# Decoder layer on eight cores: four weight roundings move from GpSimd to VectorE, and the step orders are rewritten

### Which function is being tuned?

```python
# x: (16, 256, 512), ctx: (16, 256, 128); 2 sequences a core
phi_q, phi_k = elu(x @ Wq.T + bq) + 1, elu(x @ Wk.T + bk) + 1     # "K", "Q"
kv_sum = cumsum(phi_k * (x @ Wv.T + bv), axis=1)                  # "V", the scans
x = layernorm(x + (phi_q * kv_sum * 32**-0.5) @ Wo.T + bo)        # "O"
x = layernorm(x + cross_attention(x, ctx, ctx))   # 32 query heads of 16, 8 key heads
# feed forward, fwht = Walsh-Hadamard transform of the last axis
xq = act_quant_8bit(fwht(x))
h = silu(xq @ ternary(w_gate).T) * (xq @ ternary(w_up).T)         # 512 -> 2048
x = layernorm(x + act_quant_8bit(fwht(h)) @ ternary(w_down).T)    # 2048 -> 512
# ternary(w) = clip(round(w / s), -1, 1) * s, s = mean(|w|)
```

### What does the change do?

Four of the eight raw quarters of gate and up, the gate's, are rounded on VectorE (`t_quarter.0.*`); the up and down quarters stay on GpSimd. The semaphore `rounded` becomes one for each matrix. ScalarE computes one Exp of a 128x1 tile ahead of its first step. All six order strings change, with the PSUM slots and the filler matmuls of TensorE. The first parts of the strings, to about the second tile, are shown; behind them the same steps stand in a similar order. The down tail of TensorE now ends with `c_dn` of tile 3 instead of tile 2.

```diff
@@ orders @@
-            "sp": """l_xT.0@0 l_k.0@0 l_ctx@0 l_k.1@0 l_v@0 l_k.2@0 l_xT.1@1 l_xT.1@0 l_q@0 l_ctx@1 l_xT.0@1 l_k.3@0 l_ff.0.0@0
-                l_ff.0.1@0 l_ff.0.2@0 l_ff.0.3@0 l_bo@0 l_o@0 l_ff.1.0@0 l_x@0 l_ff.1.1@0 l_ff.1.2@0 l_ff.1.3@0
-                x_stack.0@0 x_stack.1@0 x_stack.2@0 x_stack.0@1 l_x@1 x_stack.1@1 x_stack.2@1 t_load.2.0@0
...
+            "sp": """l_k.0@0 l_xT.0@0 l_k.2@0 l_xT.0@1 l_k.3@0 l_k.1@0 l_v@0 l_xT.1@0 l_q@0 l_ff.0.0@0 l_ff.0.2@0 l_ff.0.1@0 l_ctx@0
+                l_ff.0.3@0 l_xT.1@1 l_ff.1.0@0 l_o@0 l_bo@0 l_x@0 l_ff.1.1@0 l_ff.1.2@0 l_ff.1.3@0 l_had@0 l_x@1
+                l_ctx@1 x_stack.0@0 x_stack.1@0 x_stack.2@0 x_stack.0@1 x_stack.1@1 x_stack.2@1 t_load.2.0@0
...
-            "pe": """x_k.0@0/0 x_k.1@0 x_v.0@0/2 x_v.1@0 x_v.2@0 x_kst@0/3 x_k.2@0 x_q.0@0/1 x_k.3@0 x_q.1@0 x_q.2@0 x_q.3@0 x_v.3@0
-                x_k.0@1/0 x_v.0@1/3 x_k.1@1 t_sum.0@0/8 x_k.2@1 x_k.3@1 x_v.1@1 x_o@0/7 x_o@1/6 x_split@0/7
-                x_v.2@1 x_v.3@1 x_q.0@1/2 x_split@1/5 t_sum.1@0/11 x_q.1@1 x_q.2@1 s_max.0@0/3 s_max.1@0/1
-                s_max.2@0/0 x_q.3@1 x_kst@1/1 s_max.3@0/0/5 s_max.4@0/3 s_max.5@0/1 x_o@2/8 s_max.0@1/0/2
...
+            "pe": """x_k.0@0/3 x_k.0@1/1 x_k.1@1 x_k.1@0 x_k.2@0 x_v.0@0/2 x_k.3@0 x_v.1@0 x_v.2@0 x_v.3@0 x_q.0@0/3 x_q.1@0 x_q.2@0
+                x_q.3@0 x_k.2@1 t_sum.0@0/5 x_k.3@1 x_v.0@1/3 x_o@0/5 x_o@1/7 x_v.1@1 x_split@0/8 x_v.2@1
+                x_v.3@1 x_kst@0/0 x_split@1/8 x_q.0@1/1 t_sum.1@0/9 x_q.1@1 x_q.2@1 s_max.0@0/0 s_max.1@0/2
+                s_max.2@0/3 x_q.3@1 s_max.3@0/0 s_max.4@0/3/7 s_max.5@0/2/8 s_max.6@0/0 s_max.7@0/1/14
...
-            "dve": """x_k.3@0 x_v.3@0 t_abs.0@0 t_sum.0@0 x_sum@0 x_q.3@0 x_ctx@0 x_o@0 x_norm@0 x_o@1 x_split@0 x_norm@1 x_k.3@1
-                x_q2@0 x_v.3@1 t_abs.1@0 t_sum.1@0 x_split@1 x_sum@1 x_q2@1 s_max.0@0 s_max.1@0 s_max.2@0
-                x_q.3@1 x_ctx@1 s_max.3@0 s_max.4@0 s_max.5@0 x_o@2 s_max.6@0 s_max.7@0 s_max.0@1 x_norm@2 x_o@3
...
+            "dve": """x_k.3@0 x_v.3@0 x_sum@0 t_abs.0@0 x_q.3@0 t_sum.0@0 t_quarter.0.0@0 x_ctx@0 t_quarter.0.1@0 t_quarter.0.2@0
+                x_k.3@1 x_o@0 x_norm@0 x_o@1 x_split@0 t_quarter.0.3@0 x_norm@1 x_q2@0 x_v.3@1 t_abs.1@0 x_sum@1
+                t_sum.1@0 x_split@1 x_q2@1 s_max.0@0 s_max.1@0 s_max.2@0 s_max.3@0 x_q.3@1 s_max.4@0 x_ctx@1
+                s_max.5@0 s_max.6@0 s_max.7@0 x_o@2 s_mT@0 s_max.0@1 s_max.1@1 x_norm@2 x_o@3 s_max.2@1 x_norm@3
...
-            "pool": """x_prep@0 x_prep@1 t_quarter.0.0@0 t_quarter.0.1@0 t_quarter.0.2@0 x_bo@0 x_bo@1 x_o@0 s_copy@0 x_o@1
-                t_quarter.0.3@0 t_quarter.1.0@0 t_quarter.1.1@0 t_quarter.1.2@0 x_bo@2 x_bo@3 t_quarter.1.3@0
-                x_o@2 s_copy@1 x_o@3 t_quarter.2.0@0 t_quarter.2.1@0 t_quarter.2.2@0 t_quarter.2.3@0 d_ln@0
...
+            "pool": """x_prep@0 s_copy@0 x_bo@0 x_o@0 x_bo@1 x_o@1 t_quarter.1.0@0 t_quarter.1.1@0 t_quarter.1.2@0 t_quarter.1.3@0
+                x_bo@2 x_prep@1 x_o@2 x_bo@3 x_o@3 t_quarter.2.0@0 t_quarter.2.1@0 t_quarter.2.2@0 s_copy@1
+                t_quarter.2.3@0 d_ln@0 d_ln@1 d_ln@2 c_dn@0 d_ln@3 c_dn@1 c_dn@2 c_dn@3""",
@@ semaphores @@
-        rounded = sem("rounded")
+        rounded = [sem(f"rounded{m}") for m in range(3)]
@@ ScalarE, ahead of its steps @@
             act.wait_ge(consts_set, CONSTS)
+            exp(warm[:, :], neg_half[:, 0:1])
@@ ScalarE, t_sign @@
-                    act.wait_ge(rounded, QUARTERS * m + k + 1)
+                    act.wait_ge(rounded[m], k + 1)
@@ VectorE @@
+                def t_quarter(self, n, m, k):
+                    dve.wait_ge(inverse_made, m + 1)
+                    nc.vector.tensor_scalar(quarter(m, k), quarter(m, k), winv[:, m:m + 1], MAGIC, ALU.mult, ALU.add)\
+                        .then_inc(rounded[m], 1)
```

More of the change, by code:

```diff
@@ L89, in decoder_layer @@
         neg_half = sb("neg_half", [P, LT])
+        warm = sb("warm", [P, 1])
         w_mem = sb("w_mem", [P, 4, DC * D])
@@ L169, in decoder_layer @@
         orders = {
-            "sp": """l_xT.0@0 l_k.0@0 l_ctx@0 l_k.1@0 l_v@0 l_k.2@0 l_xT.1@1 l_xT.1@0 l_q@0 l_ctx@1 l_xT.0@1 l_k.3@0 l_ff.0.0@0
-                l_ff.0.1@0 l_ff.0.2@0 l_ff.0.3@0 l_bo@0 l_o@0 l_ff.1.0@0 l_x@0 l_ff.1.1@0 l_ff.1.2@0 l_ff.1.3@0
-                x_stack.0@0 x_stack.1@0 x_stack.2@0 x_stack.0@1 l_x@1 x_stack.1@1 x_stack.2@1 t_load.2.0@0
-                t_load.2.1@0 t_load.2.2@0 t_load.2.3@0 s_mT@0 x_stack.0@2 x_stack.1@2 x_stack.2@2 s_mT@1
-                x_stack.0@3 l_had@0 x_stack.1@3 x_stack.2@3 s_mT@2 s_mT@3 c_store@1 c_store@0 c_store@3
-                c_store@2""",
@@ L229, in decoder_layer @@
-            "pool": """x_prep@0 x_prep@1 t_quarter.0.0@0 t_quarter.0.1@0 t_quarter.0.2@0 x_bo@0 x_bo@1 x_o@0 s_copy@0 x_o@1
-                t_quarter.0.3@0 t_quarter.1.0@0 t_quarter.1.1@0 t_quarter.1.2@0 x_bo@2 x_bo@3 t_quarter.1.3@0
-                x_o@2 s_copy@1 x_o@3 t_quarter.2.0@0 t_quarter.2.1@0 t_quarter.2.2@0 t_quarter.2.3@0 d_ln@0
-                d_ln@1 d_ln@2 c_dn@0 d_ln@3 c_dn@1 c_dn@3 c_dn@2""",
+            "sp": """l_k.0@0 l_xT.0@0 l_k.2@0 l_xT.0@1 l_k.3@0 l_k.1@0 l_v@0 l_xT.1@0 l_q@0 l_ff.0.0@0 l_ff.0.2@0 l_ff.0.1@0 l_ctx@0
+                l_ff.0.3@0 l_xT.1@1 l_ff.1.0@0 l_o@0 l_bo@0 l_x@0 l_ff.1.1@0 l_ff.1.2@0 l_ff.1.3@0 l_had@0 l_x@1
+                l_ctx@1 x_stack.0@0 x_stack.1@0 x_stack.2@0 x_stack.0@1 x_stack.1@1 x_stack.2@1 t_load.2.0@0
+                t_load.2.1@0 t_load.2.2@0 s_mT@0 t_load.2.3@0 x_stack.0@2 x_stack.1@2 x_stack.2@2 x_stack.0@3
+                x_stack.1@3 s_mT@1 x_stack.2@3 s_mT@2 s_mT@3 c_store@1 c_store@0 c_store@3 c_store@2""",
@@ new lines, in decoder_layer @@
+            "pe": """x_k.0@0/3 x_k.0@1/1 x_k.1@1 x_k.1@0 x_k.2@0 x_v.0@0/2 x_k.3@0 x_v.1@0 x_v.2@0 x_v.3@0 x_q.0@0/3 x_q.1@0 x_q.2@0
+                x_q.3@0 x_k.2@1 t_sum.0@0/5 x_k.3@1 x_v.0@1/3 x_o@0/5 x_o@1/7 x_v.1@1 x_split@0/8 x_v.2@1
+                x_v.3@1 x_kst@0/0 x_split@1/8 x_q.0@1/1 t_sum.1@0/9 x_q.1@1 x_q.2@1 s_max.0@0/0 s_max.1@0/2
+                s_max.2@0/3 x_q.3@1 s_max.3@0/0 s_max.4@0/3/7 s_max.5@0/2/8 s_max.6@0/0 s_max.7@0/1/14
+                x_o@2/10/14 s_max.0@1/1 s_mT@0/9 s_max.1@1/0 x_o@3/8 s_max.2@1/0 s_scores.0@0/1 x_split@2/11/2
+                s_scores.1@0/2 x_kst@1/1 s_max.3@1/0 s_scores.2@0/2 s_pv.0@0/10/2 s_max.4@1/1 s_max.5@1/3
+                s_max.6@1/0 s_max.7@1/2 s_scores.3@0/1/1 x_split@3/11/7 s_pv.1@0/10 s_scores.4@0/0 t_sum.2@0/7
+                s_max.0@2/2 s_scores.5@0/1 s_max.1@2/0 s_max.2@2/3 s_mT@1/9 s_pv.2@0/8 s_max.3@2/1/2
+                s_scores.6@0/3 s_max.4@2/0 s_scores.7@0/2 s_max.5@2/3 s_max.6@2/1 s_pv.3@0/9/9 s_max.7@2/0
+                s_out@0/3 s_scores.0@1/1 s_max.0@3/2/2 s_scores.1@1/3 s_max.1@3/0/4 s_scores.2@1/1
+                s_scores.3@1/2/4 s_mT@2/11 s_pv.0@1/10 s_scores.4@1/1 s_scores.5@1/0 s_max.2@3/2 s_pv.1@1/11
+                s_scores.6@1/1 s_max.3@3/0 d_hT@0/10 s_max.4@3/2 s_scores.7@1/1 d_hx@0/10 s_scores.0@2/0
+                s_pv.2@1/7 s_pv.3@1/11 s_max.5@3/0 d_qx@0/10 s_out@1/1 s_scores.1@2/2 s_scores.2@2/0
+                c_gate.0@0/3 s_max.6@3/1 c_up.0@0/0 c_gate.1@0/2 c_up.1@0/3 d_hT@1/9 s_max.7@3/0 s_scores.3@2/1
+                d_hx@1/8 s_pv.0@2/10 s_scores.4@2/0/11 s_pv.1@2/11 s_mT@3/8 d_qx@1/9 s_scores.5@2/0
+                s_scores.6@2/1 c_gate.0@1/2 c_up.0@1/0 s_pv.2@2/10 c_gate.1@1/1 s_scores.7@2/0 c_up.1@1/2
+                c_dT.0@0/3 c_dT.0@1/1 c_dT.1@0/2 s_scores.0@3/3 c_H.0@0/1/1 c_H.1@0/2 c_dT.1@1/0 c_Z.0@1/3
+                c_Z.1@1/0 s_pv.3@2/8 c_q.0@0/1 s_out@2/3 c_zT.0@1/2 c_q.1@0/0 c_zT.1@1/3 s_scores.1@3/2
+                c_H.0@1/1 s_scores.2@3/3 c_H.1@1/2 s_scores.3@3/3 c_dn.0@0/5 c_dn.1@0 s_scores.4@3/1
+                s_scores.5@3/3 s_pv.0@3/9 s_pv.1@3/4 s_scores.6@3/3 s_scores.7@3/1 s_pv.2@3/9 c_q.0@1/0 d_hT@2/8
+                c_q.1@1/3 s_pv.3@3/5 d_hx@2/7 s_out@3/0 c_dn.0@1/11 d_qx@2/7 c_dn.1@1 c_gate.0@2/2 c_up.0@2/3/4
+                d_hT@3/4 c_gate.1@2/1 d_hx@3/10 c_up.1@2/2 d_qx@3/4 c_gate.0@3/1 c_up.0@3/2 c_gate.1@3/1
+                c_up.1@3/0 c_dT.0@3/1 c_dT.1@3/0 c_Z.0@3/1/1 c_Z.1@3/0 c_dT.0@2/3/1 c_dT.1@2/2 c_zT.0@3/1
+                c_H.0@2/3 c_H.1@2/1 c_zT.1@3/2 c_H.0@3/0 c_H.1@3/2 c_q.0@2/1 c_q.1@2/3 c_dn.0@2/6 c_dn.1@2
+                c_q.0@3/0 c_q.1@3/2/6 c_dn.0@3/7 c_dn.1@3""",
@@ new lines, in decoder_layer @@
+            "act": """t_abs.0.0@0 x_k.3@0 t_abs.0.1@0 t_abs.0.2@0 t_abs.0.3@0 x_q.3@0 t_abs.1.0@0 t_sign.0.0@0 x_k.3@1 t_sign.0.1@0
+                t_sign.0.2@0 t_abs.1.1@0 x_split@0 t_abs.1.2@0 x_q1@0 t_abs.1.3@0 x_split@1 t_sign.0.3@0 x_kst@0
+                x_q1@1 t_sign.1.0@0 t_sign.1.1@0 x_q.3@1 t_sign.1.2@0 t_sign.1.3@0 t_abs.2.0@0 s_mT@0
+                t_abs.2.1@0 t_abs.2.2@0 s_scores.0@0 x_split@2 s_scores.1@0 x_kst@1 x_q1@2 s_pv.0@0 s_scores.2@0
+                t_abs.2.3@0 s_scores.3@0 x_split@3 s_pv.1@0 s_scores.4@0 x_q1@3 s_scores.5@0 s_mT@1 t_sign.2.0@0
```

(27 more changed lines are left out.)

### What does the profiler show before the change?

The page is one execution under the profiler, slowest core; times in us unless marked ns, Lnnn a source line. Parts: engine busy times, 40 slices in busy tenths (PEclk is TensorE's granted clock), DMA queues, the critical chain, the costliest instruction groups (busy, mean ns, idle before and its releaser), DMA issues.

```text
span 250.1 us, 4256 instructions; the slowest of 8 cores (240.4 to 250.1 us)
## 1 busy us (share of the span) xinstructions
PE 222.4 (89%) x1745; PEld 160.2 (64%) x1745; DVE 171.1 (68%) x252; ACT 146.4 (59%) x158; POOL 58.3 (23%) x42
## 2 busy tenths in 40 slices
PE   6599999649985799889899998999999989999891
PEld 6488888524764656446466564899768554799750
DVE  2790113942999989999978899462862979735654
ACT  0000990870766497799986795649895353554710
POOL 0680069931546621390000000000010200000000
PEclk9989988967999799999999999999999999999997
DMA  4999999910055883304000000000000020000002
GB/s 113 282 309 372 296 239 355 331 66 0 0 158 160 290 273 135 111 20 123 29 5 0 3 3 0 0 4 3 3 0 3 0 88 0 0 3 0 0 3 84
DMA packets 9429, 24.15 MB, mean 97 GB/s; under 512 B 1337, under 2 KB 5305, under 8 KB 7490
## 3 DMA queue, kind: packets, MB, share of 16 engines
q1 hardware_dynamic: 9248, 23.79, 30.1%
q10 hardware_dynamic: 162, 0.08, 0.1%
HBM read 19.61 MB, written 1.05 MB: 83 GB/s over the span
## 4 chain that ended last, share of the span: by engine, by line
PE 62%; DVE 25%; issue 4%; DMA 4%; ACT 3%; SPq 0%; POOL 0%; POOLq 0%; DVEq 0%; ACTq 0%
PE psum L557 11%; PE psum L687 8%; PE psum L716 7%; PE psum L638 6%; DVE mneg L1067 6%; PE psum L583 5%; PE psum L622 5%; DMA w_mem<-in_L_attn_Wk 4%; DVE downT L1028 3%; PE psum L748 3%; DVE x_mem L1028 3%; PE psum L604 3%; PE psum L758 3%; PE psum L708 3%; PE psum L667 2%
## 5 line engine op out<-in xcount | busy, mean ns | idle before, releaser
L1067 DVE TENSOR_REDUCE mneg<-psum 128x4 f32<-128x1024 f32 x32 | 37.9, 1215 | 3.2 <-PE psum L604 3.0
L557 PE MATMUL psum<-x_mem,w_mem 128*128 128x256 f32 x96 | 24.0, 410 | 3.9 <-DMA w_mem<-in_L_attn_Wk 3.9
L767 ACT ACTIVATE ffn_mem<-psum 128x1024 f32<-128x1024 f32 (+1 forms) x20 | 18.2, 938 | 11.2 <-PE psum L708 7.6
L557 PEld LDWEIGHTS psum<-x_mem,w_mem 128*128 128x128 f32 x96 | 19.4, 206 | 7.4 <-DMA w_mem<-in_L_attn_Wk 2.5
L557 PE MATMUL psum<-OT,w_mem 128*128 128x256 f32 x96 | 23.9, 405 | 0.0
L557 PEld LDWEIGHTS psum<-OT,w_mem 128*128 128x128 f32 x96 | 19.0, 204 | 2.7
L622 PE MATMUL psum<-w_mem,kst 98*128 98x512 bf16 x64 | 18.9, 381 | 1.8 <-DVE mneg L1067 1.0
L604 PE MATMUL psum<-kst,w_mem 96*128 96x256 bf16 x128 | 19.0, 283 | 1.2 <-DVE mneg L1067 0.8
L1191 POOL TENSOR_TENSOR frstd<-fvare,neg_half 128x1 f32<-128x1 f32 x4 | 2.2, 548 | 75.1 <-DVE fvare L966 75.1
L1203 POOL TENSOR_SCALAR up_mem<-up_mem,winv 128x2048 f32<-128x2048 f32 x8 | 17.2, 2168 | 9.4 <-DVE winv L1005 9.4
L1143 DVE TENSOR_TENSOR ffn_mem<-ffn_mem 128x1024 f32<-128x1024 f32 x16 | 18.9, 1220 | 0.2
(11 more groups left out here) (152 smaller groups left out, 450.9 us busy)
## 6 DMA issues: line engine op xcount, KB each, us to landing
ffn_mem<-in_L_ffn_w_gate SPq DMA_DIRECT2D x4, 1024.0 KB, 19.0
up_mem<-in_L_ffn_w_up SPq DMA_DIRECT2D x4, 1024.0 KB, 28.9
up_mem<-in_L_ffn_w_down SPq DMA_DIRECT2D x4, 1024.0 KB, 5.5
w_mem<-x_mem SPq DMA_DIRECT2D x12, 128.0 KB, 2.4
w_mem<-downT SPq DMA_DIRECT2D x10, 128.0 KB, 2.6
w_mem<-in_L_attn_Wk SPq DMA_DIRECT2D x4, 256.0 KB, 10.2
w_mem<-in_L_attn_Wv SPq DMA_DIRECT2D x1, 1024.0 KB, 11.2
w_mem<-in_L_attn_Wq SPq DMA_DIRECT2D x1, 1024.0 KB, 13.7
```

The lines of the kernel that those rows point to most:

```text
L557: mm(region(u, n)[:, e * L:(e + 1) * L], wT[w][:, c, e * P:(e + 1) * P], xT[n][:, c, :], start=c == 0 and e % (BANK // L) == 0, stop=False ...
L767: return nc.scalar.activation(dst, src, ACT.Copy)
L1067: nc.vector.tensor_reduce(mneg[:, i % 2, :].rearrange("p (a c) -> p c a", c=DC)[:, g % DC, head_span(g)], region(u, i).rearrange("p (h t) ...
```

### How fast was the old version?

| What | Value |
|---|---|
| Median of 3 runs | 252.7 us |
| Profiled execution: device time / span of its slowest core (5) | 252.25 us / 250.1 us |
| Spans of the 8 cores | 240.4 to 250.1 us |
| Busy: TensorE, VectorE, ScalarE, GpSimd | 222.4, 171.1, 146.4, 58.3 us |
| TensorE busy in 0 to 42, 42 to 53, 53 to 83 us | 37.03, 6.08, 24.45 us |
| VectorE busy in 53 to 83, 83 to 130 us | 21.49 of 30, 44.22 of 47 us |
| GpSimd `x_prep@1`, first start to last end | 33.49 to 42.53 us |
| First activity on ScalarE: table load, then `t_abs.0.0` | 25.47 us, 26.76 us |

### What was predicted before the run?

TensorE was taken to bound most of the span, losing time to others up to 83 us. Terms: -9 + 2 (quarters) + 3 = -4, with earlier maxima -6; forecast 246.7 us, 80% between 241.0 and 252.5.

### What happened to the run time?

The kernel now needs 4.3% less time.

The changed kernel takes 241.9 us (median of 4 runs, 240.64 to 242.91) against 252.95 us (4 runs of the kernel before beside them). The ratio is 0.9567, 95% interval 0.951 to 0.9623: 11 us faster, where 6 us were forecast. The ratios leave out slow executions, those with one die behind at a lower granted clock or over 1.5% above the fastest of the same kernel, so a ratio and a median can rest on different executions.

A forecast was written before the change was run, and what follows sets the result against it.

The forecast's parts named there:

- The product is late because of order alone: Ahead of TensorE's O projection: K*V ready at 36.4 us, VectorE in t_sum until 41.6 us before scanning; 5.2 us wait nearly gone.
- a term without a source: Second sequence, up to 83 us: 3 us given back, and an earlier start of the maxima moving the sum from -4 to -6.
- About 9 us by the O projection: Gain up to TensorE's O projection: 5.2 us wait nearly gone, projection 3.2 us shorter, 1 to 2 us of load wait filled.
- slow projection: TensorE's O projection of two tiles, 10.1 us, was to return to about 6.9 us, 3.2 us less.
- early load wait: Two early loads cost TensorE 3.9 us; a chunk of the second sequence was to fill some 1 to 2 us.
- Four roundings on VectorE: Gate quarters added to VectorE: at most 1.9 us each, 7.6 us for four, mostly in idle time; 2 us charged.
- 3 us given back at the second sequence's norm: At x_norm@2 VectorE waits for a root queued behind GpSimd's four up quarters (8.7 us) and x_prep@1 (9.0 us); 3 us lost.
- The late orders: From 83 us on the orders are only reshuffled, plus or minus 3 us.

### Why the direction was right and half of the gain was missed

**The main cause.** Before the change VectorE's cumulative scans ran while GpSimd rounded weight quarters, and each then took up to 2.39 us instead of 0.66 us: 7.3 to 7.9 us for four on the slowest core, 2.4 us free. The new orders put the scans ahead of the scale that GpSimd's passes wait for. This shows most cleanly in the second sequence. In the changed kernel, putting the second sequence's scans back under those passes made it 249.85 us instead of 241.9 us; making GpSimd wait for those scans, with nothing else altered, brought 243.54 us. In the kernel before, the same wait on GpSimd for the scans of both sequences gave 247.95 us against 252.78 us. The move that the change is named for is not the cause: with the four gate roundings back on GpSimd the changed kernel took 241.5 us. The Trainium skill, "SBUF — State Buffer", section "Who interferes with whom", says that a VectorE instruction with two SBUF inputs contends with a GpSimd instruction that reads SBUF. For the scans, which have two, and these GpSimd passes the trace agrees: 2.39 us beside a pass of about 2.2 us, 0.66 us alone.

**"The product is late because of order alone": this step failed.** The prediction saw VectorE stand until 41.6 us in the step that makes the weight scale, and took the 7.88 us of scans behind it for their cost. K*V was ready at 36.4 us and the scans began at 41.9 us, so the order cost 5.5 us of starting time; the collision cost another 5.5 us on that core (7.88 against 2.4). The wait of TensorE for the product, ahead of the O projection, did go as forecast, from 5.2 us to none.

**One core stood for all.** The forecast was read from core 5, the slowest of that execution. Its O projections ended 7.6 us earlier after the change, and by the first gate matmul it had gained 9.8 us. The median core had gained 2.6 us by the end of the O projections, 0.7 us when TensorE began on the score maxima (a step of 1.1 us, the transposes of the first keys, had moved in between) and 6.8 us by the first gate matmul. The metric takes the slowest of eight cores, and it fell further (the span from 250.6 to 240.1 us) than the median core (245.3 to 238.0 us). The forecast had no term for this narrower spread, about 3 us; what narrowed it was not tried.

**The second sequence: a term without a source.** Between the O projection and 83 us the sum had 3 us to lose, and 2 us to gain for an earlier start of the maxima, read from no row. All eight cores of the kernel before waited 3.6 to 6.2 us for score maxima that stood behind those slow scans; on most of them that was the largest wait of TensorE up to 90 us, larger than the one before the O projection, which was 5.2 us on the slowest core and at most 2.8 us elsewhere. After the change no core waits over 1.1 us for maxima in that stretch.

**"About 9 us by the O projection": too much.** Its three parts (5.2 us of wait, 3.2 us of slow projection, 1 to 2 us of loads) add up to 9.4 to 10.4 us. On the slowest core the second tile's projection ended at 63.36 us before and at 55.77 us after, 7.6 us earlier. Two terms were mis-sized. The early load wait was to shrink by 1 to 2 us, and went from 3.9 to 5.2 us: TensorE's second chunk now stood on a load that landed at 12.3 us, 10.2 us after its issue. And the projection itself took 8.22 us, not 6.9. Its pace follows the granted clock. Before, behind the wait of 5.2 us, the clock was 0.50 from 53.3 to 58.3 us and 0.90 from there to the end, and the two tiles took 10.10 us. After, without a wait, it was still only 0.89 and 0.81 in the two halves.

**Four roundings on VectorE: over-charged.** The bound of 1.9 us each was 1.28 us alone; one beside GpSimd's addition took 2.3 us. The 2 us set for them did not reach the end: with the four passes back on GpSimd the changed kernel took 241.5 us, the same.

**3 us given back at the second sequence's norm: it did not happen.** The prediction expected VectorE to wait for an inverse root queued behind GpSimd's four up roundings and the key preparation. GpSimd was through with them at 85.4 us, when the variance for the root had been ready only since 85.2 us; VectorE passed from maxima to that norm at 87.58 us without a wait.

**The late orders: within the 3 us of play.** On the median core VectorE began on the score maxima 5.4 us earlier (at 67.9 us). Up to the first gate matmul (122.8 us) another 1.4 us were gained, and from there to the last down matmul both kernels take 108.3 us.

**How far the forecast was luck.** The direction followed from true readings of waits that went away. That 241.9 us lies inside the stated 241.0 to 252.5 us, 0.9 us above its lower end, owes something to chance: the collision, worth 6.3 us in the second sequence alone, was not in the account, and the range was wide enough to hold it.

**What stays open.** The kernel before with both groups of scans moved ahead of the weight scale takes 246.18 us, so some 4 us of the gain lie in other parts of the new orders. On the span of the median core it is more than half: 245.3 us before, 242.6 us with the scans moved, 238.0 us after. On the median core of its profiled execution the first O projection starts at 46.5 us (45.3 after), the first score maxima on VectorE at 71.8 us (67.9 after) and the first gate matmul at 127.6 us (122.8 after), so most of that lies between the first O projection and the first maxima. There its trace has a loss that the changed kernel has not. The scans stand ahead of the small sum that the scale is made from, TensorE waits 2.5 to 3.7 us for it on all eight cores, and its next 16 matmuls take 5.4 to 6.7 us where they take 3.7 us after the change. That is the size of the remainder, but no run takes this wait out alone, so it is argued and not shown. The load order, V ahead of Q and the places of the other VectorE and GpSimd steps were not tried alone. The early Exp moved the 1.28 us table load from 25.47 us to 2.50 us, into idle time; it was not tried alone either.

### What carries over to other kernels?

Before a duration goes into a sum, compare it with other executions of the same instruction and look at what GpSimd does beside it: here a scan of 256 columns took 2.4 us or 0.66 us. If a two-input VectorE instruction on the critical path overlaps long GpSimd passes, make GpSimd wait, and look at what stands behind the passes that this delays; here the wait gave 4 to 5 us in one order, although ScalarE and TensorE then waited 3 to 4 us for the late passes, and 6.3 us in another. Read a forecast for the slowest core from all the cores, as the slowest one can have waits that the others lack. A part that frees an engine may be worth nothing once the order has removed the overlap.

### What did the runs show of the hardware?

Not every GpSimd pass slows a scan. In the changed kernel on core 0 a GpSimd conversion from f32 to bf16 with a broadcast input covers the scans entirely, and they run at full speed:

```profile
29.04 4.15 POOL L1194 TENSOR_SCALAR kst_in<-c_in 128x768 bf16<-128x768 f32 x1 [28.61 <-DMA c_in<-in_ctx]
30.55 2.44 DVE L1034 TENSOR_TENSOR_SCAN downT<-downT 128x256 f32<-128x256 f32 x4
```

This pass reads SBUF too. By the Trainium skill, "SBUF — State Buffer", section "Who interferes with whom", the two would contend; here they do not, the scans ran in 2.44 us, and the measurement decides. Which property of the two passes makes the difference (the shape, the bf16 output, the broadcast) was not tried.

A wait of TensorE can cost more than its own length. With the scans of sequence 1 back under the passes TensorE waited 5.2 us on core 3, and its granted clock in the 5.4 us behind the wait was 0.50, the lower of its two levels. From 53 to 83 us the mean granted clock was 0.78 to 0.84 on the eight cores, against 0.88 to 0.98 with the collision taken out. In the kernel before with the scans moved ahead of the scale, TensorE waited 2.53 us on core 4; the clock was 0.50 in the 2.7 us behind the wait, and the next 16 matmuls took 6.73 us instead of 3.70 us.
